# Reordering the chunk recurrence and a woven-in second layer of a macaron network on one Trainium2 core

## Chip, cores and metric

The kernel runs on one core of a Trainium2 chip. The metric is the device time of one launch in microseconds (us), lower is better. All arithmetic is float32.

## What is computed

The input x has 8 batches of 1024 tokens with 256 channels. Six residual blocks follow each other; each starts with a layer norm.

```python
x = x + 0.5 * L0_ffn(ln(x))      # silu(x Wg) * (x Wu), then Wd; hidden width 768, int weights / 127
x = x + L0_attn(ln(x))           # gated delta recurrence, 16 heads, DK 64, DV 128, causal conv of 4 taps
x = x + 0.5 * L0_ffn(ln(x))
x = x + 0.5 * L1_ffn(ln(x))      # token shift, r = sigmoid(xr Wr), k = relu(xk Wk)^2, r * (k Wv)
x = x + L1_attn(ln(x))           # 16 heads of 16, rope, causal attention inside blocks of 64 tokens
x = x + 0.5 * L1_ffn(ln(x))
# the recurrence inside L0_attn, per head and token:
S = a * (S - b * k (k^T S)) + k v^T ;  o = S^T q
```

## The kernel before

The 8192 tokens are cut into 16 groups of 512. An **iteration** handles one group in three phases: the first feed-forward block and the projections with the convolution (PE, VectorE and ScalarE in turns), and then `recurrence`, which works through 8 **chunks** (`CHUNKS`, c = 0 to 7) of 64 tokens. The trace has 16 iterations of about 455 us and then one last tail alone.

The recurrence alone would leave PE waiting from chunk to chunk, so a second stream of work is woven into it: the **tail**, that is the third to sixth block of the group before. The tail is a Python generator on each engine; `fill(n)` lets it go on by n yields. Ten yields come ahead of chunk 0 (`FILL_FIRST`), then one each at three places of a chunk: fill A, fill B and fill C. So slot n = 3c, 3c+1 or 3c+2 is fill A, B or C of chunk c; there are 24 slots. In the slots two streams `late(0)` and `late(1)` (the two halves of 256 tokens) go through 20 steps each. `LATE_AT` gives the slot of every step. The steps are: 0 transpose of the normalised input and, on VectorE, `mix` (token shift); 1 `shift` (products k and r); 2 `values` with statistics and the next normalisation; 3 transpose; 4 query, key and value products and rope (`rotate`, on GpSimd `rotated`); 5 `spread`; 6 key transposes and `masked_keys` on GpSimd; 7 to 13 scores, softmax (`soft`, `sums`), weighted values (`scaled`); 14 and 15 the output product of the attention; 16 to 19 the last feed-forward block (`mix`, `shift`, `values` again). Slots 0 and 1 also hold the last two hidden tiles of half 1 (`gate_up(1, 4)`, `gate_up(1, 5)`) and its down product (`down(1)`), after the step of the slot. PSUM banks 5 to 7 are a ring (`claim`, `ring_free`) taken in the order that `tail_ring` lists.

In each chunk PE runs: `old_state` (k S, needs the new state), fill A, transposes of the output of chunk c-2 (`normal_out`, `output_t`), `from_state` and `output` of chunk c-1, `solve`, fill B, `new_state`, from chunk 5 on a part of the output projection (`projected`), `keys_t` of the next chunk, fill C. VectorE runs: `right_side`, fill A, `mean_square` of chunk c-1, fill B, `s_update` (the new state), `projected` (the addition), `keys`, `normalise` of chunk c-1, fill C. `mean_square` waits for ScalarE's squares of an output that PE makes only in this chunk. GpSimd turns its result into the scale `FR` with a power operation.

The second half of the group also needs 32x32 triangular inverses before chunk 4. GpSimd makes them column by column (`substitute`, columns 1 to 30, then `finish_cells`) between its tail work in chunks 0 and 1; then SyncE sends them through DRAM (`spill`, `scatter`), and PE takes them in chunks 3 and 4 (`inverse_q`, `inverse_t`, with copies on ScalarE). Every engine works strictly in its written order. The order is written by hand; only semaphores couple the engines. All matmuls are issued from lines 1580 and 1583, so in a row of PE the operand names and the line of the wait tell what it is.

Of the kernel before, what the change touches and what calls it, by code (L numbers as in the profile page):

```python
# [38 lines left out]
FILL_FIRST = 10  # L39
FILL = [(1, 1, 1)] * CHUNKS + [(0, 0, 0)]  # L40
SLOTS = 3 * CHUNKS
LATE_AT = ((0, 1, 2, *range(4, 21)), (3, 4, *range(6, 24)))
PREP = QK_TILES + 6
FIRST_HEADS = 10

# [11 lines left out]
def tail_ring():  # L57

    order = ["x0f", "x1f"]
    order += [f"g0{m}" for m in range(HT)] + ["g10", "d0", "g11", "g12", "g13"]  # L60
    for n in range(SLOTS):
        for h in range(2):
            if n in LATE_AT[h]:
                order += late_steps(h).get(LATE_AT[h].index(n), [])
        order += {0: ["g14", "g15"], 1: ["d1"]}.get(n, [])
    return {name: i % 3 for i, name in enumerate(order)}, order


# [14 lines left out]
def bass_macaron(nc, x_in, w_gate, w_up, w_down, wq, wk, wv, wab, a_log, dt_bias, wo, conv_w,  # L83
                 w_qk, w_va, w_out, w_r, w_k, w_v, mu, consts, out):
    ctx = ExitStack()
    with ctx:
# [77 lines left out]
        def bank(i):  # L164
            return PS[:, i, :]
# [318 lines left out]
        def _(dve):  # L484
# [66 lines left out]
            def tail(p):  # L551
# [200 lines left out]
                yield  # L752
                streams = late(0), late(1)
                for n in range(SLOTS):
                    now = [streams[h] for h in range(2) if n in LATE_AT[h]]
                    for s in now:
                        next(s)
                    if n == 0:
                        hidden(1, 4)
                        hidden(1, 5)  # L760
                    if n == 1:
                        down(1)
                    if n == 2:
                        normal(1, x, TXN, txn_ready)
                    for s in now:
                        next(s)
                    yield
# [203 lines left out]

            def recurrence(p):
                rest = tail(1 - p)

                def fill(n):
                    for _ in range(n):
                        next(rest)

                fill(FILL_FIRST)
                keys(0)  # L980
                for c in range(CHUNKS):
                    right_side(c, 0)
                    right_side(c, 1)
                    fill(FILL[c][0])
                    if c >= 1:
                        mean_square(c - 1)
                    if c == CHUNKS - 1:
                        dve.drain().then_inc(r_free, 1)
                    fill(FILL[c][1])
                    if c == CHUNKS - 1:  # L990
                        break
                    s_update(c, 0)
                    s_update(c, 1)
                    if c >= 5:
                        projected(c - 5, XS[p])
                    keys(c + 1)
                    if c >= 1:
                        normalise(c - 1, 0)
                        normalise(c - 1, 1)
                    fill(FILL[c][2])  # L1000
                last = CHUNKS - 1
                s_update(last, 0)
                s_update(last, 1)
                normalise(last - 1, 0)
                normalise(last - 1, 1)
                projected(last - 5, XS[p])
                input_stats()
                mean_square(last)
                fill(FILL[last][2])
                input_normal()  # L1010
                xt_copy()
                normalise(last, 0)
                normalise(last, 1)
                dve.drain()
                for _ in rest:
                    pass
# [34 lines left out]
        def _(pool):  # L1051
# [166 lines left out]
            def recurrence():  # L1218
                rest = tail()

                def fill(n):
                    for _ in range(n):
                        next(rest)

                for k in range(FILL_FIRST):
                    fill(1)
                    if k < 5:
                        substitute(21 + 2 * k, 23 + 2 * k)
                    if k == 4:
                        finish_cells()  # L1230
                pool.wait_ge(m_loaded, 16)
                pool.sem_inc(m_loaded, -16)  # L1232
                for c in range(CHUNKS + 1):
                    fill(FILL[c][0])
                    if c < 2:
                        substitute(1 + 15 * c, 8 + 15 * c)
                    if c == CHUNKS:
                        rstd(0)
                        rstd(1)
                    if c >= 1:  # L1240
                        pool.wait_ge(ms_ready, 1)
                        pool.sem_inc(ms_ready, -1)  # L1242
                        q.tensor_tensor(out=FR[:, :], in0=MS[:, :], in1=NHALF[:, :], op=ALU.pow).then_inc(fr_ready, 1)  # L1243
                    fill(FILL[c][1])
                    if c < 2:
                        substitute(8 + 15 * c, 16 + 15 * c)
                    if c == 1:
                        finish_cells()
                    fill(FILL[c][2])
                for _ in rest:  # L1250
                    pass
# [30 lines left out]
        def _(act):  # L1282
# [22 lines left out]
            def tail():  # L1305
# [95 lines left out]
                    yield  # L1401
                streams = late(0), late(1)
                for n in range(SLOTS):
                    for h in range(2):
                        if n in LATE_AT[h]:
                            next(streams[h])
                    if n == 0:
                        gate(1, 4)
                        gate(1, 5)
                    yield  # L1410

            def tanh_of(i):
# [46 lines left out]
            def recurrence():  # L1459
                rest = tail()  # L1460

                def fill(n):
                    for _ in range(n):
                        next(rest)
# [18 lines left out]
                    inverse_t(0, y, bank(2 + y))  # L1483
                fill(1)
                for c in range(CHUNKS):
                    fill(FILL[c][0])
                    if c == 4:
                        inverse_t(1, 1, bank(2))
                        act.drain().then_inc(a_done, 1)
                    if c >= 2:  # L1490
                        output(c - 2, 0)
                    if c == 3:
                        inverse_q(0, bank(2))
                    for x in range(2):
                        act.wait_ge(u_ps, 1)
                        act.sem_inc(u_ps, -1)
                        a.activation(US[c % 2][:, 512 * x:512 * x + 512], bank(x), ACT.Copy).then_inc(u_ready, 1)
                    if c >= 1:
                        square_out(c - 1, 0)
                    if c >= 2:  # L1500
                        output(c - 2, 1)
                    if c >= 1:
# [75 lines left out]
        def _(pe):  # L1578
# [85 lines left out]
            def tail():  # L1664
# [172 lines left out]
                    yield  # L1837
                streams = late(0), late(1)
                for n in range(SLOTS):
                    for h in range(2):  # L1840
                        if n in LATE_AT[h]:
                            next(streams[h])
                    if n == 0:
                        gate_up(1, 4)
                        gate_up(1, 5)
                    if n == 1:
                        down(1)
                    if n == SLOTS - 1:
                        for free in ring_free:
                            pe.wait_ge(free, 1)  # L1850
                            pe.sem_inc(free, -1)
                    yield
# [151 lines left out]
            def recurrence(rest):  # L2004
# [98 lines left out]
                for c in range(CHUNKS):  # L2103
# [1 line left out]
                        pe.wait_ge(s_ready, 2)  # L2105
                        pe.sem_inc(s_ready, -2)
                    old_state(c)
                    if c != 4:
                        pe.wait_ge(kh_ready, 1)
                        pe.sem_inc(kh_ready, -1)  # L2110
                    fill(FILL[c][0])
                    if c == 4:
                        pe.wait_ge(ti_ready, 1)
                        pe.sem_inc(ti_ready, -1)
                        inverse_t(1, 1, bank(2))
                    if c >= 2:
                        normal_out()
                    if c >= 2 and c != 4:
                        output_t(c - 2, 0)
                    if c >= 1:  # L2120
                        from_state(c - 1)
                        output(c - 1, 0)
                    if c == 4:
                        pe.wait_ge(ti_ready, 1)
                        pe.sem_inc(ti_ready, -1)
                        output_t(c - 2, 0)
                    if c == 3:
                        copied()
                        pe.wait_ge(d_back, 96)
# [16 lines left out]
                    if c == 3:  # L2146
                        copied()
                        inverse_q(1, 1, bank(2))
                    new_state(c)
                    if c in (2, 4):  # L2150
                        copied()
# [1 line left out]
                        pe.wait_ge(qp_ready, 1)  # L2153
                        pe.sem_inc(qp_ready, -1)
                    if c >= 5:
                        copied()
                        projected(c - 5)
                        added()
                    keys_t(c + 1)
                    fill(FILL[c][2])  # L2160
# [140 lines left out]
```

## Time and profile before

| | |
|---|---|
| median of 3 runs | 7480.82 us (7474.48 to 7487.58) |
| the profiled execution | 7487.58 us, its span 7484.5 us |
| PE busy | 6325.5 us, 85% of the span |
| VectorE busy | 4573.0 us, 61% |
| ScalarE busy | 2618.9 us, 35% |
| GpSimd busy | 2267.8 us, 30% |
| mean granted TensorE clock | 0.917 |

The span runs from the first to the last instruction. "PE" is TensorE's matmuls, "DVE" VectorE, "ACT" ScalarE, "POOL" GpSimd, "SP" SyncE. A name with a q is the sequencer, which waits for semaphores. In a row of the timeline the bracket holds the idle time of the engine before the row and the wait that ended it; in a row by line it is busy time, mean duration in ns and idle time. The iteration looked at closely is the one from 2789.9 to 3245.2 us.

### The profile page before, as it was taken

The page shows a single profiled execution, that of the slowest core. Times are in us where ns is not written, and L with a number is a line of the kernel's source. Part 1 is how long each engine was busy: PE and PEld are TensorE (multiplying, and loading weights), DVE is VectorE, ACT ScalarE, POOL GpSimd, SP SyncE. Part 2 cuts the span into 40 slices and gives each one's busy share as a digit, 9 for nine tenths or more (in the row PEclk, how much of TensorE's full clock was granted, in tenths as well). Part 3 has the DMA queues.
Part 4 walks back from the last instruction along what each step waited for, and adds up shares of the span by engine and source line. Part 5 has one row for each costly group of instructions (what it writes and reads, how often), then busy time and mean ns, then how long its engine had stood idle before and what let it go on. Part 6 is the DMA issues. An engine that isn't in the chain of part 4 may idle for free. (4 is left out here: it accounts for less than half of the span.)

```text
span 7484.5 us, 162627 instructions
## 1 busy us (share of the span) xinstructions
PE 6325.5 (85%) x60192; PEld 4574.5 (61%) x60192; DVE 4573.0 (61%) x9685; ACT 2618.9 (35%) x5275; POOL 2267.8 (30%) x3893
## 2 busy tenths in 40 slices
PE   7888888988889888888888888788888888888887
PEld 4665746656566665656657566565755657566575
DVE  6556675665756657565566656657556575655664
ACT  3334242332424325243242423324233252432421
POOL 2513224151331514215133241423315133151321
PEclk9899998999989999898988989899899998999998
DMA  1110001011010110001100010110101010011100
GB/s 53 33 38 22 27 31 38 29 28 34 21 36 29 32 41 22 23 29 32 41 22 27 31 36 31 22 40 21 35 29 32 30 33 23 29 32 41 22 27 5
DMA packets 376536, 226.37 MB, mean 30 GB/s; under 512 B 336896, under 2 KB 353920, under 8 KB 367488
## 3 DMA queue, kind: packets, MB, share of 16 engines
q1 hardware_dynamic: 375680, 215.29, 9.9%
q8 instruction: 496, 8.13, 0.4%
q14 instruction: 360, 2.95, 0.1%
HBM read 156.54 MB, written 58.72 MB: 29 GB/s over the span
## 5 line engine op out<-in xcount | busy, mean ns | idle before, releaser
L1580 PE MATMUL PS<-BIG 64*64 64x128 f32 (+3 forms) x23200 | 1094.5, 260 | 235.9 <-PEq L2026 105.5
L827 DVE SCALAR_TENSOR_TENSOR PS<-BIG,CW,PS 128x512 f32<-128x512 f32 x1536 | 1155.8, 753 | 215.6 <-DVEq L825 137.3
L1580 PEld LDWEIGHTS PS<-BIG 64*64 64x64 f32 (+2 forms) x23200 | 933.1, 138 | 379.9 <-issue 368.6
L1580 PE MATMUL PS<-XT,BIG 128*128 128x512 f32 x2048 | 1068.4, 655 | 50.1 <-PEq L1891 50.1
L1583 PE MATMUL PS<-CST,BIG 128*128 128x128 f32 x3536 | 558.5, 296 | 312.8 <-PEq L1658 82.8
L1583 PEld LDWEIGHTS PS<-CST,BIG 128*128 128x128 f32 x3536 | 415.8, 149 | 434.6 <-issue 417.8
L1243 POOL TENSOR_TENSOR FR<-MS,NHALF 128x8 f32<-128x8 f32 x128 | 209.9, 1640 | 1485.2 <-POOLq L1242 1303.7
L1580 PEld LDWEIGHTS PS<-XT,BIG 128*128 128x128 f32 x2048 | 400.7, 207 | 399.5 <-issue 390.3
L1089 POOL TENSOR_TENSOR RSTD<-VAR,NHALF 128x2 f32<-128x2 f32 x202 | 142.3, 704 | 1602.0 <-POOLq L1088 1595.3
L1580 PE MATMUL PS<-BIG,CST 128*128 128x256 f32 (+1 forms) x1360 | 507.8, 519 | 112.1 <-PEq L1961 98.9
L1171 POOL TENSOR_TENSOR BIG<-BIG 128x30 f32<-128x30 f32 (+14 forms) x960 | 499.9, 521 | 136.4
L1168 POOL TENSOR_TENSOR BIG<-BIG 128x30 f32<-128x30 f32 (+14 forms) x960 | 474.5, 494 | 184.4 <-POOLq L1232 52.9
L1580 PE MATMUL PS<-XT,WG 128*128 128x256 f32 (+1 forms) x1200 | 444.3, 497 | 45.2 <-PEq L1652 20.7
L1580 PE MATMUL PS<-BIG,VO 128*128 128x256 f32 x2080 | 467.1, 382 | 0.9 <-PEq L2210 0.9
L1580 PEld LDWEIGHTS PS<-BIG,CST 128*128 128x128 f32 x1360 | 266.0, 207 | 330.1 <-issue 304.3
L1580 PEld LDWEIGHTS PS<-CST,BIG 64*64 64x64 f32 (+1 forms) x4224 | 329.8, 165 | 187.8 <-issue 185.2
L1580 PEld LDWEIGHTS PS<-BIG,VO 128*128 128x128 f32 x2080 | 393.5, 190 | 66.0 <-issue 14.3
L1580 PE MATMUL PS<-XT,WU 128*128 128x256 f32 (+1 forms) x1200 | 413.8, 469 | 0.0
L958 DVE TENSOR_REDUCE MS<-BIG 128x4 f32<-128x512 f32 x256 | 174.1, 685 | 373.7 <-DVEq L957 373.6
L1415 ACT ACTIVATE BIG<-PS 128x512 f32<-128x512 f32 x512 | 304.2, 594 | 204.1 <-ACTq L1414 204.0
L1580 PE MATMUL PS<-WD,BIG 128*128 128x256 f32 x1584 | 352.5, 381 | 21.6 <-PEq L1626 18.3
L1580 PE MATMUL PS<-CST,BIG 64*64 64x64 f32 (+1 forms) x4224 | 334.1, 235 | 29.1 <-PEq L1858 20.4
(152 smaller groups left out, 10194.1 us busy)
## 6 DMA issues: line engine op xcount, KB each, us to landing
BIG<-in_wv SPq DMA_DIRECT2D x16, 2048.0 KB, 7.4
BIG<-in_wo SPq DMA_DIRECT2D x16, 2048.0 KB, 8.7
BIG<-in_wq SPq DMA_DIRECT2D x16, 1024.0 KB, 4.9
BIG<-in_wk SPq DMA_DIRECT2D x16, 1024.0 KB, 7.6
cells_in<-BIG SPq DMA_DIRECT2D x128, 128.0 KB, 2.7
BIG<-cells_in SPq DMA_DIRECT2D x32, 512.0 KB, 3.7
cells_out<-BIG SPq DMA_DIRECT2D x32, 512.0 KB, 2.6
cells_nat<-BIG SPq DMA_DIRECT2D x32, 512.0 KB, 3.6
```

The lines of the kernel that those rows point to most:

```text
L827: op = v.scalar_tensor_tensor(y, pre[:, j:j + G], CW[:, i * TAPS + j:i * TAPS + j + 1], y, ALU.mult, ALU.add)
L958: v.tensor_reduce(MS[:, 4 * x:4 * x + 4], v3(SQO[c][:, 512 * x:512 * x + 512], 4), AX, ALU.add)
L1089: q.tensor_tensor(out=RSTD[:, 2 * k:2 * k + 2], in0=VAR[:, 2 * k:2 * k + 2], in1=NHALF[:, 0:2], op=ALU.pow).then_inc(rstd_ready, 1)
L1168: q.tensor_tensor(out=tmp, in0=each(cells[:, 0:j, j], j, w), in1=over(cells[:, j, j + 1:SUB], j, w), op=ALU.mult)
L1171: q.tensor_tensor(out=cells[:, 0:j, j + 1:SUB], in0=cells[:, 0:j, j + 1:SUB], in1=tmp, op=ALU.add)
L1243: q.tensor_tensor(out=FR[:, :], in0=MS[:, :], in1=NHALF[:, :], op=ALU.pow).then_inc(fr_ready, 1)
L1415: a.activation(TH[:, (i % 2) * G:(i % 2) * G + G], conv_bank(i), ACT.Tanh, scale=0.5).then_inc(cth_ready, 1)
L1580: return nc.tensor.matmul(out_, l, r, start=start, stop=stop)
L1583: return nc.tensor.matmul(out_, in_, ident, is_transpose=True, start=True, stop=True)
```

## The change

Four edits, on all engines in step. (1) `LATE_AT`: steps 0, 1, 2 of stream 0 move one slot later (slots 1, 2, 3), step 1 of stream 1 from slot 4 to 5; all later steps stay. Inside slots 0 and 1 the hidden tiles and `down(1)` now come before the step. (2) VectorE: `mean_square(c-1)` moves from between fill A and fill B to after `keys`; `normalise(c-1)` moves behind fill C; the addition of `projected` moves ahead of `s_update`. The signal `r_free`, which lets the next x be loaded, moves behind the last state update. (3) GpSimd: the 30 columns are cut into six pieces of 5 over chunks 0, 1 and 2 instead of four pieces of 7 or 8 over chunks 0 and 1; the second piece of a chunk comes after fill B but ahead of `FR`; `FR` comes after fill B. (4) PE and ScalarE: `projected` ahead of `new_state`; in chunk 4 `inverse_t(1, 1)` ahead of fill A.

```diff
-LATE_AT = ((0, 1, 2, *range(4, 21)), (3, 4, *range(6, 24)))
+LATE_AT = ((*range(1, 21),), (3, *range(5, 24)))
...
@@ VectorE, recurrence
                     fill(FILL[c][0])
-                    if c >= 1:
-                        mean_square(c - 1)
-                    if c == CHUNKS - 1:
-                        dve.drain().then_inc(r_free, 1)
                     fill(FILL[c][1])
                     if c == CHUNKS - 1:
                         break
+                    if c >= 5:
+                        projected(c - 5, XS[p])
                     s_update(c, 0)
                     s_update(c, 1)
-                    if c >= 5:
-                        projected(c - 5, XS[p])
                     keys(c + 1)
+                    if c >= 1:
+                        mean_square(c - 1)
+                    fill(FILL[c][2])
                     if c >= 1:
                         normalise(c - 1, 0)
                         normalise(c - 1, 1)
-                    fill(FILL[c][2])
                 last = CHUNKS - 1
                 s_update(last, 0)
                 s_update(last, 1)
+                mean_square(last - 1)
+                dve.drain().then_inc(r_free, 1)
@@ GpSimd, recurrence
                     fill(FILL[c][0])
-                    if c < 2:
-                        substitute(1 + 15 * c, 8 + 15 * c)
+                    if c < 3:
+                        substitute(1 + 10 * c, 6 + 10 * c)
+                    if c < CHUNKS:
+                        fill(FILL[c][1])
+                    if c < 3:
+                        substitute(6 + 10 * c, 11 + 10 * c)
+                    if c == 2:
+                        finish_cells()
...
-                    fill(FILL[c][1])
-                    if c < 2:
-                        substitute(8 + 15 * c, 16 + 15 * c)
-                    if c == 1:
-                        finish_cells()
+                    if c == CHUNKS:
+                        fill(FILL[c][1])
@@ TensorE, recurrence
                     old_state(c)
-                    if c != 4:
+                    if c == 4:
+                        pe.wait_ge(ti_ready, 1)
+                        pe.sem_inc(ti_ready, -1)
+                        inverse_t(1, 1, bank(2))
+                    else:
                         pe.wait_ge(kh_ready, 1)
                         pe.sem_inc(kh_ready, -1)
                     fill(FILL[c][0])
...
+                    if c >= 5:
+                        copied()
+                        projected(c - 5)
                     new_state(c)
...
                     if c >= 5:
-                        copied()
-                        projected(c - 5)
                         added()
                     keys_t(c + 1)
```

## Rows read from the trace of the kernel before

**Rows 1.** The page, busy time of PE over the whole span.
```profile
PE 6325.5 (85%) x60192; PEld 4574.5 (61%) x60192; DVE 4573.0 (61%) x9685; ACT 2618.9 (35%) x5275; POOL 2267.8 (30%) x3893
```
**Rows 2.** Waits of PE: total us, times, longest.
```profile
PE PS L1580 <- PEq L2026: 105.5, 32, 5.8
PE PS L1580 <- PEq L1711: 96.0, 42, 4.4
PE PS L1583 <- PEq L1658: 82.8, 38, 4.4
PE PS L1580 <- PEq L1646: 22.9, 32, 0.7
```
**Rows 3.** Windows: length, five engines' busy time, granted clock, DMA.
```profile
3020.00:3030.00 10.00, 4.70 (x52) 4.00 (x52) 3.13 (x8) 0.60 (x1) 8.19 (x13) 0.66 0.01 2
3092.00:3102.00 10.00, 9.43 (x164) 6.83 (x164) 5.56 (x12) 1.50 (x3) 1.44 (x3) 0.66 0.01 2
3126.00:3134.00 8.00, 5.08 (x52) 3.85 (x54) 5.50 (x12) 0.60 (x1) 0.00 (x0) 0.58 0.01 2
3134.00:3216.00 82.00, 71.60 (x850) 60.91 (x848) 44.97 (x128) 20.65 (x37) 9.34 (x8) 1.00 0.08 24
```
**Rows 4.** Waits of VectorE: the one at mean_square.
```profile
DVE MS L958 <- DVEq L957: 373.6, 209, 6.6
```
**Rows 5.** Timeline of PE, chunks 0 and 1: down product, transpose of half 1.
```profile
3008.82 5.34 PE L1580 MATMUL PS<-WD,BIG 128*128 128x256 f32 x24
...
3023.49 1.09 PE L1583 MATMUL PS<-CST,BIG 128*128 128x128 f32 x4 [3.69 <-PEq L1658]
```
**Rows 6.** Timeline of VectorE, chunks 0 and 1: mix twice, down product, normalisation.
```profile
3002.12 1.67 DVE L592 SCALAR_TENSOR_TENSOR BIG<-BIG,MU,XT 128x256 f32<-128x256 f32 x4
...
3014.31 0.69 DVE L572 SCALAR_TENSOR_TENSOR XB<-PS,XB 128x512 f32<-128x512 f32 x1 [8.87 <-DVEq L571]
...
3016.25 0.17 DVE L496 TENSOR_SCALAR VAR<-MVR 128x2 f32<-128x2 f32 x1
...
3034.67 3.00 DVE L592 SCALAR_TENSOR_TENSOR BIG<-BIG,MU,XT 128x256 f32<-128x256 f32 x4
```
**Rows 7.** By line, GpSimd, window 3016 to 3060: the columns, transpose, scale.
```profile
L1171 POOL TENSOR_TENSOR BIG<-BIG 128x184 f32<-128x184 f32 (+14 forms) x23 | 13.0, 567 | 3.3
L1168 POOL TENSOR_TENSOR BIG<-BIG 128x184 f32<-128x184 f32 (+14 forms) x23 | 12.4, 541 | 2.8
L1177 POOL COPY BIG<-BIG 128x1024 f32<-128x1024 f32 x1 | 2.0, 1990 | 0.1
L1243 POOL TENSOR_TENSOR FR<-MS,NHALF 128x8 f32<-128x8 f32 x1 | 1.6, 1648 | 0.2 <-POOLq L1242 0.2
```
**Rows 8.** Timeline of SyncE: last issues of the inverses' way back.
```profile
3061.11 1.34 SPq L428 DMA_DIRECT2D BIG<-cells_nat  x2
```
**Rows 9.** DMA issues: KB each, median us from issue to landing.
```profile
BIG<-cells_nat SPq DMA_DIRECT2D x64, 128.0 KB, 3.7
```
**Rows 10.** Timeline of PE, chunks 3 to 7: the rows that end waits.
```profile
3079.89 3.09 PE L1580 MATMUL PS<-BIG 32*32 32x32 f32 x96 [1.97 <-PEq L2130]
...
3106.58 1.84 PE L1580 MATMUL PS<-BIG 32*32 32x32 f32 x64 [2.20 <-PEq L2114]
...
3128.92 1.54 PE L1580 MATMUL PS<-KQ,BIG 64*64 64x256 f32 x6 [4.37 <-PEq L1711]
...
3159.25 1.06 PE L1583 MATMUL PS<-CST,BIG 128*128 128x128 f32 x8 [2.88 <-PEq L1810]
...
3188.48 2.12 PE L1580 MATMUL PS<-BIG 64*64 64x128 f32 x32 [1.30 <-PEq L2026]
```
**Rows 11.** Timeline of VectorE, end of the recurrence: state update, normalise, mean square.
```profile
3194.32 2.16 DVE L943 SCALAR_TENSOR_TENSOR S<-S,CE,PS 128x128 f32<-128x128 f32 x8 [0.29 <-DVEq L940]
3196.39 1.28 DVE L932 TENSOR_TENSOR BIG<-PS,FR 128x512 f32<-128x512 f32 x2
...
3206.64 1.34 DVE L958 TENSOR_REDUCE MS<-BIG 128x4 f32<-128x512 f32 x2
```

More of the change, by code:

```diff
@@ L61, in tail_ring @@
     for n in range(SLOTS):
+        order += {0: ["g14", "g15"], 1: ["d1"]}.get(n, [])
         for h in range(2):
@@ L64, in tail_ring @@
                 order += late_steps(h).get(LATE_AT[h].index(n), [])
-        order += {0: ["g14", "g15"], 1: ["d1"]}.get(n, [])
     return {name: i % 3 for i, name in enumerate(order)}, order
@@ L754, in tail @@
                 for n in range(SLOTS):
-                    now = [streams[h] for h in range(2) if n in LATE_AT[h]]
-                    for s in now:
-                        next(s)
                     if n == 0:
@@ L762, in tail @@
                         down(1)
+                    now = [streams[h] for h in range(2) if n in LATE_AT[h]]
+                    for s in now:
+                        next(s)
                     if n == 2:
@@ L1403, in tail @@
                 for n in range(SLOTS):
+                    if n == 0:
+                        gate(1, 4)
+                        gate(1, 5)
                     for h in range(2):
@@ L1406, in tail @@
                             next(streams[h])
-                    if n == 0:
-                        gate(1, 4)
-                        gate(1, 5)
                     yield
@@ L1485, in recurrence @@
                 for c in range(CHUNKS):
-                    fill(FILL[c][0])
                     if c == 4:
@@ L1489, in recurrence @@
                         act.drain().then_inc(a_done, 1)
+                    fill(FILL[c][0])
                     if c >= 2:
@@ L1839, in tail @@
                 for n in range(SLOTS):
-                    for h in range(2):
-                        if n in LATE_AT[h]:
-                            next(streams[h])
                     if n == 0:
@@ L1847, in tail @@
                         down(1)
+                    for h in range(2):
+                        if n in LATE_AT[h]:
+                            next(streams[h])
                     if n == SLOTS - 1:
@@ L2114, in recurrence @@
                         pe.sem_inc(ti_ready, -1)
-                        inverse_t(1, 1, bank(2))
                     if c >= 2:
                         normal_out()
-                    if c >= 2 and c != 4:
                         output_t(c - 2, 0)
@@ L2122, in recurrence @@
                         output(c - 1, 0)
[L2123 to L2126, printed above, removed]
                     if c == 3:
```

## The prediction

> **What bounds the kernel now.** I read the page first, then the waits, the windows, and the timelines of one iteration (2789.9 to 3245.2), engine by engine; I laid the waits of five other iterations beside it, and they come at the same places with nearly the same lengths. PE is busy for 85% of the span [rows 1], so what can be won lies in its waits and its clock. In the recurrence PE waits 27 us of an iteration, summed over its brackets in the timeline. The chief ones: for `right_side` (L2026, 105.5 us in 32 waits, [rows 2]), of which the long one stands in chunk 1; for the ring bank or key behind L1711; for the normalised input behind L1658. The reader should see the second cost of a wait in [rows 3]: in the stretch of the wait of 3.69 us and after a wait of 2.20 near 3092 the granted clock is 0.66, after the wait of 4.37 it is 0.58, a mix of 1.2 and 2.4 GHz; from 3134 to 3216, with waits up to 2.88 us, it is 1.00. Half clock costs PE some 17 us of an iteration now (34 us of such stretches in the recurrence). So stall and slow clock together are 44 us an iteration, 16 times: about 700 us.
>
> VectorE idles 373.6 us at `mean_square` [rows 4], 23 us an iteration. That is the wait which edit 2 takes away. It is worth only what PE waits because of it.
>
> **Opening, slots 0 to 5 (edit 1).** Now `down(1)` starts at 3008.82 [rows 5] and its addition on VectorE at 3014.31, the statistics end at 3016.42 [rows 6]. After the change it follows `solve(0)`, which I put at 3004.4. The product takes 5.3, so VectorE starts at 3009.8 and has the statistics at 3011.9. Only now comes `mix(0)`: 2.7 us in all at 3002, where its four products took 1.67, and 3.9 in all at 3034, where they took 3.00 beside GpSimd's columns [rows 6]. I take 3.3: 3015.2. PE, through with `keys_t(1)` at 3012.6, waits 2.6 for it. In exchange the two waits of 3.69 and 4.81 us in chunk 1 go: the transpose of half 1 finds its input, and `solve(1)` its right side. A wait of 1.5 us appears in slot 4, since `normal(0)` now follows `mix(1)`. By chunk 2 PE is 7 to 8 us ahead of before.
>
> The Trainium skill, page "SBUF — State Buffer", section "SBUF: two separate sides", says that VectorE operations with two SBUF inputs and GpSimd operations exclude each other on one shared port pair. The pair of `mix` rows agrees with it. By the page alone every `mix` and column update that meet would queue in full.
>
> **The columns (edit 3) take the gain back.** A column is 567 + 541 ns and two gaps of 0.14, about 1.4 us; the wide ones in the middle about 1.5 [rows 7]. GpSimd now stands at `rstd(1)` in slot 1 until `down(1)` is done, with only 5 columns behind it instead of 7. From then on its order is a chain: 5 columns (6.6), `rstd(0)` for `values(0)`, 10 columns (15.2), `FR` (1.65), then VectorE's normalise, right side, spread and values (7.8 with statistics), `rstd`, 5 columns (6.8), key masks (2.4), 5 columns (4.9), diagonal and transposing copy (2.3). From the statistics of `values(0)` to the end this is 43 us with three `rstd` steps of about 0.8 and the hand-overs, and PE's clock does not enter. `values(0)` has its statistics at 3026.3 (shift 4.9 between full and half clock, `old_state` 0.95, product 1.8, VectorE 2.9 and the right side before it). So the inverses end at 3069.3. Then comes the road through DRAM: before, the last issue ended at 3062.45 [rows 8], 8.4 after the copy ended at 3054.02, and landed some 3.2 to 3.7 later [rows 9]: 11.6 in all. PE gets them at 3080.9. Before, it took them at 3079.89 [rows 10], and the inverses were then no limit: their data had landed 14 us earlier. Stage result: **+1.0 us** (-1.4 with full clock and the short mix, +3.8 with half clock and the long one). The 7 to 8 us of the opening are gone, as two waits: some 3 us in slot 8, where the key masks stand behind 5 columns, and 4 to 7 us in chunk 3.
>
> **Chunk 3 to the output of chunk 4.** A wait that long is followed by half clock: the inverse, solve, transpose and output rows (4.6 us at full clock) slow down by up to 3.3, of which ScalarE's copy gives back some: +1.6 (-0.3 to +2.5). Up to `solve(4)` I find 0 (-3 to +1.5): the softmax chain on VectorE has `mean_square` (1.85) where `normalise` (1.28) was [rows 11], PE's wait for the inverse copy comes ahead of slot 12's work instead of behind it (2.20 before, [rows 10], some 5.8 after), and the wait ahead of `keys_t(4)` gets too short to slow the clock. From there to the output of chunk 4: -0.3; the wait of 0.99 for a ring bank, held by `mean_square`, goes, the one of 4.37 [rows 10] stays, since `mean_square` now stands ahead of `scaled(0, 3)`.
>
> **Chunks 5 and 6 (edits 2 and 4).** With `projected` ahead of `new_state` the wait of 0.7 for the addition goes [rows 2], twice: -0.7 each. But the 7.17 us of the product no longer lie over `s_update`. VectorE's chain from `new_state` on is now: state update 2.16, keys 0.7, `mean_square` 1.85, fill C, `normalise` 1.28 [rows 11]. In chunk 5 fill C is `mix` and `scaled(1, 3)`, which PE awaits in slot 18: the wait of 2.88 [rows 10] becomes 4.6, +1.7 at full clock and up to +4.7 with half clock behind it; I take +3.2. In chunk 6 fill C is `values` 1.5 and `mix` 2.6, so `normalise(5)` ends 10.2 after `new_state`; PE has 4.7 us of work (keys, product, transpose, old state), and slot 21 is empty. It waits 5.5 and still has three pieces (2.4) before `solve(7)`. Before it waited 1.30 there [rows 10]. +3.9 at full clock, +7.2 with half clock; after so long a wait I take +6.5.
>
> `r_free` costs nothing: the new x would land some 11 us after `solve(7)`, and VectorE reads it after the output product, 13 us after. If that cover were gone it would cost at most the 4 us of the load. `inverse_t(1, 1)` on ScalarE before fill A is hidden in PE's wait. In the last tail, alone after the loop, one step loses its cover under `down(1)`: 0 to 6 us once, I take 3.
>
> **Sum.** 1.0 + 1.6 + 0 - 0.3 - 0.7 + 3.2 - 0.7 + 6.5 = 10.6 us an iteration. 16 x 10.6 + 3 = 173 us. The profiled execution took 7487.6; 7661 for its like, and its own lead over the median of 7480.8 is 7 us: 7654, rounded **7650 us**, 2.3% slower.
>
> **Rivals.**
> A (the forecast), 0.47: 7570 to 7745.
> B, faster: the clock stays at its full level. The half-clock stretches vanish with the two waits of chunk 1, and the new waits are not followed by any, as the 2.88 us of chunk 5 mostly is not now. Then every term has its low end: -1.4 - 0.3 - 3 - 0.3 - 0.7 + 1.7 - 0.7 + 3.9 = -0.8 an iteration, 7468; if PE also runs the stretch of chunk 5, now at 0.58 [rows 3], at full clock, 1 to 2 us more: 7440 to 7460. It decides as soon as the half-clock loss falls from 17 to about 10 us. For it: the shorter waits have no slow clock behind them. Against: waits of 2.2 have. 0.23.
> C, hidden anyway: half the waits I lay out overlap with ones already there, the inverses come about when PE does, 1 to 5 us an iteration: 7470 to 7570. 0.20, of which 0.09 within 0.2%.
> D, the chain is longer: the columns and VectorE's two-input operations hinder each other throughout, and the state of chunk 3 slips with half clock: terms at their high end, 3.8 + 2.5 + 1.5 - 0.3 - 0.7 + 4.7 - 0.7 + 7.2 = 18.0, 7760. 0.10.
>
> **The numbers.** From the cases: slower by over 0.2% 0.47 + 0.11 + 0.10 = 0.68, within 0.2% 0.09 (what a measurement of this kernel can tell from no change), faster 0.23. The range runs from 7455 to 7745, into B and short of D; A alone is 7570 to 7745.
>
> **What would show it.** Right: PE's wait of 3.69 and 4.81 in chunk 1 gone; a wait at the inverses in chunk 3 (today's L2130) of 4 us or more, with GpSimd's transposing copy in chunk 2, some 13 to 16 us later against the start of the recurrence; a wait for the normalised output in chunk 7 of about 5.5; VectorE's idle time at `mean_square` near 0; mean clock at or below 0.917. Wrong: a clock clearly above 0.917, or no wait in chunks 3 and 7; then the durations I laid out end to end overlap more than I saw, and B or C holds.

## The result and the profile after

The changed kernel takes 7726.18 us (median of 4 runs, 7718.63 to 7734.81); the kernel before, beside it on the same chip, 7477.65 (4 runs, 7469.46 to 7487.58). The ratio is 1.0332, 95% interval 1.0315 to 1.035: 3.3% slower. The likely value was 7650, the range 7455 to 7745.

The first view is the busy line of the page; the mean granted clock of the core is 0.904, for 0.917 before.

```profile
PE 6374.1 (83%) x60192; PEld 4627.0 (60%) x60192; DVE 4577.7 (59%) x9685; ACT 2620.1 (34%) x5275; POOL 2256.2 (29%) x3893
```

The span grew by 7723.9 - 7484.5 = 239.4 us. PE's 60192 matmuls, the same number as in [rows 1], are busy 6374.1 - 6325.5 = 48.6 us longer, which I put down to the slower clock. The other 190.8 us are waiting. The time at 1.2 GHz, 2 x (1 - clock) x span, is 1242 us before and 1483 after. Laid over PE's instructions, the clock records of the two traces put 140 us of the increase under matmuls and some 99 us into waits, where a slow clock costs nothing. VectorE, ScalarE and GpSimd do what they did.

The waits of PE (total us, times, longest):

```profile
PE PS L1586 <- PEq L2078: 166.8, 75, 5.1
...
PE PS L1583 <- PEq L2131: 96.2, 16, 6.8
PE PS L1583 <- PEq L1655: 96.1, 73, 4.9
PE PS L1583 <- PEq L2113: 75.0, 16, 5.5
```

New line numbers are 1 to 4 off the old ones, and a line like L2131 stands for all semaphores waited for at that place. The wait of 105.5 us for the addition and `right_side` [rows 2] is no longer among the large ones. In its place stand the normalised output (L2078; before it 34.9 us), the inverses in chunk 3 (L2131; before 31.5), the ring and, through `claim`, the mixed input (L1655; before 37.5), the copy of the inverse in chunk 4 (L2113; before 35.7) and slot 18 (L1813, 69.9; before 49.1). L1714, for the ring bank or key, has 119.8 for 96.0. VectorE's wait at `mean_square` [rows 4] is gone.

The timeline of PE, one iteration in which `keys_t(0)` starts at 3086.99:

```profile
3106.75 3.37 PE L1583 MATMUL PS<-BIG,WKR 128*128 128x256 f32 x8 [3.29 <-PEq L1655]
...
3122.96 0.63 PE L1586 MATMUL PS<-CST,BIG 128*128 128x128 f32 x4 [2.87 <-PEq L1661]
...
3165.44 0.63 PE L1586 MATMUL PS<-CST,BIG 128*128 128x128 f32 x4 [2.07 <-PEq L2078]
3173.59 5.44 PE L1583 MATMUL PS<-BIG 32*32 32x32 f32 x96 [5.63 <-PEq L2131]
...
3202.72 2.91 PE L1583 MATMUL PS<-BIG 32*32 32x32 f32 x80 [4.70 <-PEq L2113]
...
3226.24 1.54 PE L1583 MATMUL PS<-KQ,BIG 64*64 64x256 f32 x6 [4.86 <-PEq L1714]
3233.38 1.04 PE L1586 MATMUL PS<-CST,BIG 128*128 128x128 f32 x4 [1.64 <-PEq L2078]
...
3259.63 1.09 PE L1586 MATMUL PS<-CST,BIG 128*128 128x128 f32 x4 [4.17 <-PEq L1813]
...
3291.53 1.09 PE L1586 MATMUL PS<-CST,BIG 128*128 128x128 f32 x4 [5.11 <-PEq L2078]
```

Against [rows 10], in order: 1.97 became 5.63 (inverses), 2.20 became 4.70 (inverse copy), 4.37 became 4.86, 2.88 became 4.17 (slot 18), and 1.30 before `solve(7)` gave way to 5.11 for the output of `normalise(5)`. The waits of 2.07 and 1.64 for a normalised output in chunks 3 and 5 were not foreseen. In chunk 1 the 3.69 [rows 5] is gone; 3.29 stands for `mix(0)` and 2.87 for the transpose of half 0's normalised input.

The windows of the same iteration (length; busy time of PE, its weight loads, VectorE, ScalarE, GpSimd; clock; DMA): over chunks 0 to 2 the clock is 0.95, from the wait for the inverses on it is 0.87. The same two stretches of the iteration before (2999.8 to 3079.9 and on to 3245.2) have 0.91 and 0.93, and [rows 3] had 1.00 for 82 us of the second.

```profile
3090.80:3173.00 82.20, 66.70 (x800) 53.21 (x798) 53.15 (x131) 17.79 (x31) 43.50 (x67) 0.95 0.10 24
3173.00:3353.00 180.00, 150.35 (x1753) 117.95 (x1754) 85.08 (x210) 44.38 (x76) 18.53 (x20) 0.87 0.09 31
```

Who makes PE wait in chunk 3? GpSimd's transposing copy, and behind it SyncE's last issue:

```profile
3159.97 1.97 POOL L1177 COPY BIG<-BIG 128x1024 f32<-128x1024 f32 x1
```
```profile
3168.94 1.27 SPq L428 DMA_DIRECT2D BIG<-cells_nat  x2
```

The copy ends at 3161.94 and PE starts at 3173.59, 11.7 later: the road through DRAM is now the limit. In each of 15 iterations of this trace PE starts 0.14 us after the last of these transfers has landed; in the kernel before it started 12.7 to 14.6 us after. And in chunk 2 `normalise(0)` on VectorE (L932) waits 4.24 us, because its `FR` started only at 3135.27, behind ten columns in a row:

```profile
3135.27 1.65 POOL L1249 TENSOR_TENSOR FR<-MS,NHALF 128x8 f32<-128x8 f32 x1 [0.24 <-POOLq L1097]
```
```profile
3137.07 1.29 DVE L932 TENSOR_TENSOR BIG<-PS,FR 128x512 f32<-128x512 f32 x2 [4.24 <-DVEq L931]
```

One iteration may mislead by a microsecond, so the following table has medians over 15 iterations of each trace: us from the start of `keys_t(0)` to the start of the row named. "End" is the start of the next iteration, taken at VectorE's first addition of the first feed-forward block (3245.2 in the kernel before). The other columns are experiments told below; in "old pieces" the columns are back in four pieces, but `FR` stays behind them.

| | before | after | old pieces | edit 2 undone | both undone | `FR` first |
|---|---|---|---|---|---|---|
| `keys_t(2)` | 46.1 | 37.7 | 38.2 | 37.6 | 38.3 | 38.4 |
| `from_state(1)` | 58.0 | 54.2 | 59.2 | 54.0 | 56.9 | 54.4 |
| end of transposing copy | 57.5 | 75.0 | 54.6 | 75.8 | 56.5 | 56.5 |
| inverses, chunk 3 | 82.6 | 87.5 | 87.4 | 87.6 | 81.6 | 81.3 |
| `keys_t(4)` | 96.6 | 101.8 | 102.3 | 102.2 | 95.6 | 95.1 |
| `keys_t(5)` | 125.2 | 131.5 | 132.1 | 133.0 | 126.3 | 124.8 |
| `keys_t(6)` | 156.2 | 164.9 | 164.0 | 162.7 | 155.4 | 158.4 |
| `keys_t(7)` | 183.8 | 194.7 | 195.0 | 192.0 | 183.8 | 188.2 |
| `from_state(7)` | 207.6 | 223.5 | 224.5 | 218.0 | 209.5 | 217.0 |
| end | 249.1 | 265.6 | 266.9 | 260.6 | 251.5 | 259.1 |
| mean iteration | 454.3 | 468.6 | 470.6 | 463.2 | 455.0 | 462.2 |

After less before is 14.3 us an iteration: by means, 16.3 more from `keys_t(0)` to the end, and 2.0 less from the start of the iteration to `keys_t(0)`, 201.5 for 203.5. 16 x 14.3 = 229 and some 10 once behind the loop make the 239.4.

### The profile page after: what moved, and what is told of

The parts are those of the page before. It is cut to its first block and busy times, and to the rows that moved or that the text cites. A ratio compares the mean times of both kernels' runs of the same rounds, so it can differ in the third digit from the quotient of the medians.

```text
span 7723.9 us, 162627 instructions
## 1 busy us (share of the span) xinstructions
PE 6374.1 (83%) x60192; PEld 4627.0 (60%) x60192; DVE 4577.7 (59%) x9685; ACT 2620.1 (34%) x5275; POOL 2256.2 (29%) x3893
## 5 line engine op out<-in xcount | busy, mean ns | idle before, releaser
L1583 PE MATMUL PS<-BIG 64*64 64x128 f32 (+3 forms) x23200 | 1074.9, 260 | 278.8 <-PEq L2131 96.2
L1583 PE MATMUL PS<-XT,BIG 128*128 128x512 f32 x2048 | 1037.3, 639 | 45.9 <-PEq L1894 45.9
L1586 PE MATMUL PS<-CST,BIG 128*128 128x128 f32 x3536 | 613.0, 315 | 431.4 <-PEq L2078 166.8
L1586 PEld LDWEIGHTS PS<-CST,BIG 128*128 128x128 f32 x3536 | 454.6, 159 | 573.5 <-issue 554.2
L1583 PE MATMUL PS<-BIG,CST 128*128 128x256 f32 (+1 forms) x1360 | 489.9, 504 | 102.0 <-PEq L1964 99.2
L943 DVE SCALAR_TENSOR_TENSOR S<-S,CE,PS 128x128 f32<-128x128 f32 x1024 | 275.8, 341 | 221.9 <-DVEq L940 221.9
```

Of the source, the lines that this page charges most:

```text
L943: i = v.scalar_tensor_tensor(S[:, new + m * DV:new + m * DV + DV], S[:, old + m * DV:old + m * DV + DV], CE[:, decay_at(c, m):decay_at(c, ...
L1583: return nc.tensor.matmul(out_, l, r, start=start, stop=stop)
L1586: return nc.tensor.matmul(out_, in_, ident, is_transpose=True, start=True, stop=True)
```

## The experiments

The theory was the prediction's: in chunk 3 the columns set the time, in chunks 4 to 7 the late `normalise` does, and the opening is a gain that the columns eat. Each experiment takes one part back out of the changed kernel or puts one alone into the kernel before. All ratios are to the kernel before.

**The four old pieces of columns, over chunks 0 and 1, with `FR` still behind them.** This undoes edit 3 but for the place of `FR`, which edit 3 had moved behind the second piece.

```diff
-                    if c < 3:
-                        substitute(1 + 10 * c, 6 + 10 * c)
+                    if c < 2:
+                        substitute(1 + 15 * c, 8 + 15 * c)
                     if c < CHUNKS:
                         fill(FILL[c][1])
...
```

> The changed kernel with edit 3 undone: the columns in four pieces of 7 and 8 in chunks 0 and 1, the diagonal and the transposing copy in chunk 1, FR after fill B as in the changed kernel. Theory (the columns are late): the copy ends some 15 us earlier than the 75.0 us after keys_t(0) of the changed kernel, PE's wait at the inverses (6.0 us an iteration) falls under 2, but FR(0) now stands behind 15 columns, so normalise(0) comes about 6 us later and takes part of it back; net 2 to 6 us an iteration, 7630 to 7695 us. Rival (the columns hide under the softmax chain anyway): the wait goes elsewhere in chunk 3, 7715 to 7735 us.

Measured 7748.59 us, 1.0344 (1.0322 to 1.0366): no gain at all, above both of the ranges given. The copy ends 20 us earlier (54.6), but PE reaches the inverses at 87.4 as before. It no longer waits for them. The line of the wait also holds the one for ScalarE's copy of the transposed output, and these rows tell the two apart:

```profile
3159.85 1.44 SPq L428 DMA_DIRECT2D BIG<-cells_nat  x2
```
```profile
3184.60 0.60 ACT L1473 ACTIVATE VO<-PS 128x512 f32<-128x512 f32 x1 [0.20 <-ACTq L1471]
```
```profile
3185.50 4.86 PE L1583 MATMUL PS<-BIG 32*32 32x32 f32 x90 [3.16 <-PEq L2131]
```

The inverses landed 20 to 22 us before PE's start in every iteration; PE starts 0.30 after the end of ScalarE's copy in every one. So the 50.6 us left of the 96.2 at this line are for the copy, as the 31.5 of the kernel before were, and the waits for normalised outputs rose from 166.8 to 219.2. This is a second chain: `FR`, `normalise(0)`, the softmax work behind it on VectorE, an exponential and the copy on ScalarE. `FR(0)` now stands behind 15 columns and starts 54.9 after `keys_t(0)`, where the changed kernel has 48.3 and the kernel before 44.8. So the experiment took out one chain and lengthened the other. In the changed kernel itself the second chain is not the limit: ScalarE's copy has ended 2.4 to 3.7 us before PE starts.

**Edit 2 undone: `mean_square`, `normalise` and `FR` at their old places.**

```diff
                     fill(FILL[c][0])
+                    if c >= 1:
+                        mean_square(c - 1)
...
-                    fill(FILL[c][2])
                     if c >= 1:
                         normalise(c - 1, 0)
                         normalise(c - 1, 1)
+                    fill(FILL[c][2])
```

> The changed kernel with edit 2 undone: mean_square between fill A and B, normalise ahead of fill C, FR ahead of fill B; projected still ahead of s_update, columns still in six pieces. Theory (the late normalise is the second half of the loss): PE's waits for the normalised output (10.4 us an iteration) fall to 2 or less, the wait in slot 18 from 4.2 to about 3.5, and 6 to 9 us an iteration come back: 7580 to 7630 us. Rival (the columns alone): the columns' wait in chunk 3 stays and sets the pace, less than 3 us come back: above 7680 us.

7638.79 us, 1.0208 (1.0191 to 1.0226), 0.1% above the range given. `FR` goes back with the other two, ahead of fill B and of the second piece; the six pieces stay. The inverses come at 87.6 again, by the first chain: PE starts 0.14 after the last transfer lands, as in the changed kernel, and ScalarE's copy has ended 5 to 7 us earlier. The gain is all in chunks 5 to 7 (from `keys_t(5)`, 1.5 late, to `from_state(7)`, 5.4 early).

```profile
PE PS L1580 <- PEq L2128: 112.5, 16, 8.2
```

**Both undone** (edits 1 and 4 stay; the diff is the sum of the two above).

> The changed kernel with edits 2 and 3 both undone (mean_square, normalise, FR and the column pieces as before; LATE_AT, projected ahead of new_state and the chunk 4 order stay changed). Either alone left the inverses of chunk 3 where the changed kernel has them, 87.4 to 87.6 us after keys_t(0). Theory (two chains reach chunk 3 at the same time, the columns with their road through DRAM, and FR behind the columns with normalise(0) and normalise(1) behind it): with both undone the inverses start at about 82, keys_t(7) at 185 to 188 (chunk 4 order and projected cost a little), and 7490 to 7545 us come out. Rival (edit 1 or the order of chunk 4 sets chunk 3): still 86 or later, above 7580 us.

7507.87 us, 1.0044 (1.0026 to 1.0062), as expected. The inverses are at 81.6, and here as in the kernel before it is ScalarE's copy that releases PE there. So two chains can hold chunk 3: the columns with their road through DRAM (87.5 in the changed kernel, 87.6 with edit 2 undone), and `FR` with what follows it (87.4, once 15 columns stand ahead of it).

**`FR` ahead of the second piece of columns, columns in the old pieces, `normalise` still late.** This undoes edit 3 in full as far as edit 2 lets it (`FR` needs the late `mean_square`), and leaves what the late places on VectorE cost.

```diff
                     if c < CHUNKS:
                         fill(FILL[c][1])
-                    if c < 3:
-                        substitute(6 + 10 * c, 11 + 10 * c)
...
                         q.tensor_tensor(out=FR[:, :], in0=MS[:, :], in1=NHALF[:, :], op=ALU.pow).then_inc(fr_ready, 1)
+                    if c < 2:
+                        substitute(8 + 15 * c, 16 + 15 * c)
```

> The changed kernel with the columns in their four old pieces and FR ahead of the second piece of a chunk instead of behind it; mean_square after keys and normalise behind fill C stay. Theory (the first undoing of edit 3 failed only since FR(0) came behind 15 columns): normalise(0) about 8 us earlier than there, the inverses at 82 to 85, the waits of chunks 4 to 7 as in the changed kernel: 7640 to 7690 us. But mean_square(0) stands after keys on VectorE, so GpSimd waits idle for it ahead of its second piece, and the copy ends 5 to 8 us later than the 54.6 there. Rival (the late normalise delays chunk 3 by itself): inverses at 87, above 7710 us.

7626.7 us, 1.02 (1.0186 to 1.0215), a little better than expected; the copy ends at 56.5, 1.9 later than with `FR` behind the pieces, where 5 to 8 were expected. The inverses are at 81.3 and `FR(0)` starts at 43.7, so `FR` behind 15 columns was what held the first experiment, by 1.4% (1.0344 to 1.02). The late places on VectorE cost the 1.6% from 1.0044 to 1.02. The six pieces alone, with edit 2 undone, cost as much, 1.0044 to 1.0208, and both together 2.9%: nearly the sum. No run has the six pieces with `FR` ahead of them and `normalise` late. With the old pieces `keys_t(6)` is 2.1 later than in the kernel before, `keys_t(7)` 4.4, `from_state(7)` 9.4.

**The late `normalise` undone in chunk 6 alone.**

```diff
                     fill(FILL[c][0])
+                    if c == 6:
+                        mean_square(c - 1)
...
-                    if c >= 1:
+                    if c == 6:
+                        normalise(c - 1, 0)
+                        normalise(c - 1, 1)
+                    elif c >= 1:
                         mean_square(c - 1)
```

> The changed kernel with edit 2 undone in chunk 6 alone (mean_square(5) between fill A and B, normalise(5) ahead of fill C, FR(5) ahead of fill B). Theory: the wait of 5.11 us for the normalised output in chunk 7 becomes one of 1.3 to 2 before solve(7), the half clock behind it goes, and the stretch from the old state of chunk 7 to from_state(6), 7.2 us, falls to about 1.6; of this some 1.9 returns at solve(7): 4 to 6 us an iteration, 7630 to 7665 us. Rival (VectorE's total work sets the pace in chunks 6 and 7): under 2 us an iteration, above 7695 us.

7703.02 us, 1.0296 (1.028 to 1.0313): the sign is right, the size is a third of what was expected and inside the rival's bound. The wait before `solve(7)` is 1.93 instead of 5.11 and `from_state(6)` comes 5.6 us earlier, but `from_state(7)` only 3.2 and the end only 1.6. The wait that is left:

```profile
3283.85 3.07 PE L1592 MATMUL PS<-BIG 64*64 64x128 f32 x32 [1.93 <-PEq L2038]
```

It takes 1.9 of the 5.6 back, as laid out; behind it the waits of the recurrence (1.44, 0.87, 2.18) are the same as in the changed kernel. The largest rest, 1.6 us, is lost in the stretch from the start of the iteration to `keys_t(0)` (203.1 for 201.5 in the mean), where this trace has 36.8 us at 1.2 GHz an iteration for 29.8. Whether the early `normalise` causes that is open. That VectorE's total work sets the pace, the rival's reason, is not what these rows show.

**Edit 1 alone, in the kernel before.**

```diff
-LATE_AT = ((0, 1, 2, *range(4, 21)), (3, 4, *range(6, 24)))
+LATE_AT = ((*range(1, 21),), (3, *range(5, 24)))
...
+                    if n == 1:
+                        down(1)
                     now = [streams[h] for h in range(2) if n in LATE_AT[h]]
```

> The kernel before with edit 1 alone (steps 0 to 2 of stream 0 and step 1 of stream 1 one slot later, hidden tiles and down product first). Theory (the opening gains, the rest takes it back): the waits of 3.69 and 4.8 to 5.7 us in chunk 1 go, mix costs 1 to 3 us, and with the columns in their old place 4 to 7 us an iteration stay: 7370 to 7415 us. Rival (edit 1 is the harm, since mix and values of half 0 now stand behind the down product's statistics): 7490 us or more.

7483.68 us, 1.0002 (0.9989 to 1.0015): no change, and neither of the two theories. The waits:

```profile
PE PS L1580 <- PEq L1652: 145.2, 103, 4.8
...
PE PS L1580 <- PEq L2026: 20.7, 16, 1.3
```

Against [rows 2], L2026 lost 84.8 us and L1658 17.0 (82.8 to 65.8); L1652 gained 107.7 over its 37.5. The wait has only changed its name: `shift` now waits for `mix`, which stands behind `down(1)`, where `solve(1)` had waited for its right side. PE is 1.1 us ahead at the inverses of chunk 3 (81.6 for 82.6) and level again at `keys_t(5)`. The iteration takes 454.1 for 454.3. What follows the start of the last iteration takes 9.4 us more (608.2 for 598.8). The tail alone behind the loop shows part of it: with no chunk between the steps, the changed order waits longer for `mix` and for the normalised input.

```profile
7364.82 3.75 PE L1580 MATMUL PS<-BIG,WKR 128*128 128x256 f32 x8 [4.85 <-PEq L1652]
...
7380.67 1.09 PE L1583 MATMUL PS<-CST,BIG 128*128 128x128 f32 x4 [5.88 <-PEq L1658]
```

In the kernel before the two were 2.61 and 4.23: 3.9 of the 9.4 us. The rest is left open.

**Edit 4's order of `projected` alone, in the kernel before** (with its addition ahead of `s_update` on VectorE).

```diff
+                    if c >= 5:
+                        copied()
+                        projected(c - 5)
                     new_state(c)
```

> The kernel before with the output projection of chunks 5 and 6 ahead of new_state on TensorE and its addition ahead of s_update on VectorE, nothing else. Theory: two waits of 0.72 us for the addition go, but the state update is no longer under the product, the waits in slot 18 and before solve(7) grow by 0.7 each: within 0.2% of before, 7463 to 7493 us. Rival (the uncovered state update is what costs in chunks 5 and 6 of the changed kernel): 4 us an iteration or more, 7540 us or more.

7501.5 us, 1.0021 (1.0011 to 1.003): 8.5 us above the range given, slower by a measurable 0.2%. The wait in slot 18 grew from 49.1 to 60.7 us in total, 0.7 an iteration, as laid out, since the 7.17 us of the product no longer cover `s_update`. The profiled execution has the iteration of the kernel before (454.4 for 454.3), so the trace does not show where the 0.2% lie.

**`mean_square` after fill B, and `FR` behind it, nothing else**, to see whether a late `mean_square` without a late `normalise` takes VectorE's 373.6 us [rows 4] to profit.

```diff
                     fill(FILL[c][0])
+                    fill(FILL[c][1])
                     if c >= 1:
                         mean_square(c - 1)
                     if c == CHUNKS - 1:
                         dve.drain().then_inc(r_free, 1)
-                    fill(FILL[c][1])
```

> The kernel before with one move: mean_square(c-1) after fill B instead of between fill A and B (GpSimd's FR after fill B too, still ahead of the second column piece), normalise in its old place ahead of fill C. Theory (the idle time at mean_square is worth something only where VectorE is the late one, chunk 4): the ring wait of 0.99 us goes and the one of 4.37 shrinks, 1 to 3 us an iteration: 7430 to 7470 us. Rival: mean_square now stands ahead of the state update wherever VectorE is late, 1.85 us on the path in chunks 1 to 6: 7490 to 7560 us.

7524.12 us, 1.0062 (1.0046 to 1.0078): slower, as the rival said. The same with edit 1 added:

> The same with edit 1 (LATE_AT and the order in slots 0 and 1). Edit 1 alone came out at 7484 against 7479. Theory: the two add up, edit 1 gives nothing by itself: as b_ms_late within 0.3%. Rival (edit 1's gain of 1 us at the inverses was eaten by VectorE being late in chunk 4): 15 us or more below b_ms_late.

7478.38 us, 0.9993 (0.9979 to 1.0007). The theory, that edit 1 gives nothing, fails by this, and its rival holds: edit 1 is worth 0.7% here, where alone it was worth nothing. That it moves PE's waits to where the late `mean_square` is covered is my reading; no run shows it. In both, the longest wait for the ring bank or key grew from 4.4 to 6.1.

**Chunk 4 alone: `mean_square(3)` inside fill C, behind the scaled values that PE awaits, `normalise(3)` behind it.** The wait of 4.37 [rows 10] was the longest of that stretch.

```diff
                     scaled(h, 0)
+                    if h == 1 and between is not None:
+                        between()
...
                     fill(FILL[c][2])
+                    if c == 4:
+                        normalise(c - 1, 0)
+                        normalise(c - 1, 1)
```

> The kernel before with mean_square(3) moved into fill C of chunk 4, between scaled(1, 0) and soft(1, 3), where VectorE waits 1.9 us for scores, and normalise(3) behind that fill. Theory (the ring bank for the scores of half 1 waits for scaled(0, 3), which stands behind mean_square and normalise): the waits of 0.99 and 4.37 us at the scores fall to 2 to 3 together, 1 to 3 us an iteration: 7430 to 7465 us. Rival (what is won there is given back where normalise(3) now holds up the right side of chunk 5): 7470 to 7490 us.

7492.88 us, 1.0016 (1.0007 to 1.0026). L1711's 96.0 us became 60.4 and the wait for the normalised output rose from 34.9 to 59.4: given back, as the rival said, and a little more. With edit 1 as well:

> The same with edit 1, so a kernel that keeps the part of the change that does no harm. Theory (edit 1 is 1 us an iteration ahead at the inverses of chunk 3 and loses it to VectorE in chunk 4): now both are kept, 7410 to 7450 us. Rival (the clock decides: edit 1's waits of 3.5, 2.9 and 2.2 us in chunks 0 and 1 are worth as much as the two long ones): as b_split4 within 0.2%.

7484.06 us, 1.0006 (0.9997 to 1.0015), where a gain was expected: a miss. At last the same with the old order kept in the tail behind the loop, the best that the experiments point to:

```diff
+            last_tail(True)
             for _ in tail(1):
                 pass
```

> As b_split4_at, but the last tail, which runs alone after the loop, keeps the slots, the order inside slots 0 and 1 and the ring order of the kernel before. In the trace of b_split4_at the iterations are 1.3 us shorter than before, and what follows the last mark (the last recurrence and the lone tail) is 10.8 us longer. Theory (edit 1 takes a step out from under the down product in the lone tail, once): those 10 us come back and nothing else changes, 7460 to 7475 us, 0.1 to 0.25% faster than before. Rival (the lone tail's extra time is from somewhere else, such as the order of the last recurrence): 7480 to 7490 us.

7474.34 us for 7475.09, 1.0 (0.9989 to 1.0011). What follows the start of the last iteration shrinks from 609.6 to 604.4, half of the 10 us that were expected back. No version tried is measurably faster than the kernel before.

## Why the prediction was right in its sign and short in its size

**The stage up to the inverses, +1.0 predicted, +4.8 measured.** This is the term that was mis-sized most, and it lies beyond its own high end of +3.8. The place and the chain were right. The sizes: the copy ended at 75.0 after `keys_t(0)` and not at 73.3 (+1.7); the road through DRAM took 12.0 in the median and not 11.6 (+0.4); and the iteration looked at closely had its inverses at 83.9, the median is 82.6 (+1.3). Together that is 3.4 of the 3.8 that were missing. The waits of 3.69 and 4.81 did go, and PE was 3.8 us ahead at `from_state(1)`, not 7 to 8. Of the 8.4 at `keys_t(2)`, 3.6 is only the moved `shift`. The new waits were 3.29 and 2.87 for 2.6 and 1.5, and the one for the key masks in slot 8 was 1.70 for some 3.

What the prediction did not say is how close a second way to the same place lies. The columns and the road through DRAM are what PE waits for in chunk 3, in every iteration. But ScalarE's copy, at the end of the chain through VectorE's softmax, has ended only 2.4 to 3.7 us before PE's start and PE can follow it by 0.3, so a faster road alone could have won 2 to 3.4 us there, by my estimate. The first experiment did not acquit the columns: with `FR(0)` 6.6 us later, it had put a longer second chain in their place.

**Two-input operations beside GpSimd.** `mix(0)` took 2.43 us after the change, beside columns that started at 3103.80, for the 1.67 without them and the 3.00 in [rows 6]; I had taken 3.3 in all with its copies, and 3.5 came of it (3102.93 to 3106.45).

```profile
3104.02 2.43 DVE L592 SCALAR_TENSOR_TENSOR BIG<-BIG,MU,XT 128x256 f32<-128x256 f32 x4
```

The Trainium skill, page "SBUF — State Buffer", section "SBUF: two separate sides", says that such a pair shuts each other out for whole instructions. Four column operations of about 0.48 us start in that stretch; queued in full, the row would be about 1.67 + 1.9 = 3.6, an estimate by the page. The row has 2.43, so here the exclusion is partial at most, and the measurement decides.

**After the wait of chunk 3, and up to `solve(4)`: +1.6 and 0 predicted, +0.3 measured** up to `keys_t(4)`, inside the bounds. That ScalarE's copy gives back what half clock takes is not shown: its wait ahead of `keys_t(4)` went from 2.20 to 1.94 only. The wait for the inverse copy ahead of `solve(4)` is 4.70 for some 5.8.

**`keys_t(4)` to `keys_t(6)`: -0.3 and -0.7 predicted, +3.5 measured** (+1.1 and +2.4). This step failed in sign. I followed VectorE's chain for `right_side` and the softmax there, and did not ask when `normalise(3)` and `normalise(4)` are wanted. The waits of 1.64 and its like for the normalised output stand here. With edit 2 undone the same stretch is 60.5 for 59.6 before and 63.1 after: 2.6 of the 3.5 are edit 2's.

**Chunk 5, +3.2 less 0.7 predicted, +2.3 measured** (`keys_t(6)` to `keys_t(7)`). Slot 18 waits 4.17; 4.6 was laid out.

**Chunk 6 and 7, +6.5 predicted, +5.0 measured** to `from_state(7)` and +0.5 more to the end. The wait is 5.11 for 5.5. But the size of the wait is not the worth of its cause: undoing it in chunk 6 gave 1.4 us an iteration (23 us in 16): 1.9 came back as the older wait before `solve(7)`, and 1.6 went outside the recurrence.

**Projected ahead of `new_state`, -0.7 twice.** The short waits went. But alone this order took 1.5 us from the stretch `keys_t(5)` to `keys_t(6)` and added 1.9 between `from_state(6)` and `from_state(7)`, where the forecast had no term, and it made the kernel 0.2% slower.

**The tail behind the loop, 3 us (0 to 6) predicted, about 10 measured.** Two waits grew in it, not one, and they explain less than half. It is outside its bounds and small in the sum.

**The clock.** Its mean fell from 0.917 to 0.904, as laid out, and rival B with it. Of my 10.6 us some 5.7 were half clock (1.6, 1.5 of the 3.2 and 2.6 of the 6.5), 4.9 were waits. From `keys_t(0)` to the end of the iteration the traces have 58.7 us at 1.2 GHz for 35.8 and PE is busy 6.8 us longer; with the same matmuls I count that as the clock's share, near the 5.7. The waits there grew by 9.5, twice what I had. What brings the total back towards the forecast is luck: from the start of the iteration to `keys_t(0)`, where I had no term, there are 29.8 us at 1.2 GHz for 38.2 and PE is busy 3.9 us less, so that the stretch is 2.0 shorter in spite of longer waits. That is why PE's busy time over the whole span grew by 48.6 / 16 = 3.0 an iteration only.

**The sum.** 14.3 for 10.6 us an iteration, 239 for 173 in all. The mechanism of the forecast held in its sign, in the places of its waits and in VectorE's freed 373.6 us, which bought nothing; the sizes of the first stage and the sign of the stretch through chunks 4 and 5 did not. Rival C is out: the total is nearly three times its high end of 5 an iteration. Rival D's size, 18.0, was not reached, though its first part, the longer chain of columns, is what the first stage shows.

## What to carry to other kernels

A wait of an engine that is not the bound is a place where later work could stand, not time to be won: before moving the waiting work later, ask for each of its uses when the bounding engine wants the result, in every chunk and not just in the one where the change looks largest. When one suspect is taken out and the time stays, look what releases the wait now: the experiment may have lengthened a second chain, and the first is not acquitted. The time from the last landing to the start of the waiting row tells which chain binds, in one trace. And an order that is neutral in an interleaved loop can cost in the tail that runs alone, where no other stream covers its waits.

## What was not expected of the hardware

A mean clock can fall by 0.013, and 241 us more be spent at 1.2 GHz, while the matmuls lose only 48.6 us: of the increase some 99 us lie in waits. And the clock differs by stretch: in the changed kernel it is lower within the recurrence and higher ahead of it. The time at 1.2 GHz ahead of `keys_t(0)` runs from 29 to 39 us an iteration over the traces (38.2 before, 29.8 after, 39.2 with the old pieces, 31.6 with `projected` moved alone); which of the edits moves it, if any, stays open. The way of 32x32 blocks through DRAM, from the end of the copy on GpSimd to PE's first use, took 12.0 us in the median of the changed kernel and 11.8 with edit 2 undone, as long as eight to nine of the columns it follows (about 1.4 us each [rows 7]); it counts as work of the chain as soon as its cover is gone. From `keys_t(7)` to the end every kernel with edit 4 takes 2.7 to 6.1 us longer than the 64.9 us before; in the kernel with `projected` moved alone it is 2.7.
